# Softmax of a two-sample decoder layer: dividing by the row sums after the attend instead of before the transposes

## The chip, the cores and the metric

The kernel runs on one Trainium2 chip, on all 8 of its cores. Each core computes two of the 16 samples by itself; no core waits for another. The time is device microseconds of the slowest core, from the launch's first to its last instruction on the device. A core has five engines that run side by side and each take their instructions in order: TensorE (PE, matmuls and transposes), VectorE (DVE), ScalarE (ACT), GpSimd (POOL) and SyncE (SP), which issues transfers.

## What is computed

Each sample is 128 rows (tokens) of 256 numbers. Everything is float32. In short:

```
x = x + self_attention(layernorm(x))                 # 16 heads of 16, causal
x = x + cross_attention(layernorm(x), ctx)           # 16 heads of 16, with biases, no mask
y = layernorm(x)
for l in range(2):
    h = shift_token(y); q, k, v = split(h @ wqkv[l]) # 8 heads of 64
    q, k = rotary(l2norm(q)*qs, l2norm(k)*ks)
    y = y + causal_softmax(8 q k^T) v @ wo[l]        # one window of 128
    h = layernorm(shift_token(y)) * g + b
    a, g = split(h @ w1[l] + b1[l]); y = y + (a * gelu(g)) @ w2[l] + b2[l]
x = x + y
```

## The kernel before

All weights are loaded once at the start by transfers that SyncE issues in a written order; the first weights (`w_self`) are issued by ScalarE's queue at the same time. Both samples go through the same steps. A long text, `ORDER`, names every step with its sample, and each engine executes its part of these steps exactly in that order (`follow`). So what an engine does next is fixed by hand, and an instruction at the head of a queue that waits holds everything of both samples behind it. Semaphores carry the dependences.

Each sample has four PSUM banks of 512 columns: S[0], S[1] ("scores"), T ("transposes") and O ("outputs"). Phases are SELF, CROSS, LOCAL0 and LOCAL1. The 16 heads of the wide phases are handled as four quads of four heads, the 8 heads of a local phase as two quads: quad j holds the heads 2t + j. The steps of attention are, for each quad:

- *scores*: matmuls into the quad's bank; in SELF and the local phases a matmul in bfloat16 first writes the causal mask (`add_masks`, L357);
- *maximum* (`quad_max`, L576) on VectorE, negated, one number for each head and row. In the local phases `scale_max` (L586) multiplies it by the inverse norm;
- *exponentials* (L745) on ScalarE, one for each head, which also give the row sum `rsum`;
- *row sums* (`reciprocals`, L592) on VectorE, 4 numbers a row;
- *normalise probabilities* (L812) on GpSimd: all 4 x 128 probabilities of a row by their reciprocals;
- *transposes* (L402) on TensorE, four, and *read transposes* (L598 on VectorE in the wide phases, L753 on ScalarE in the local ones);
- *attend* (L412, L422): values times transposed probabilities, so that the result comes out transposed, with heads along the partitions. In the wide phases quad j fills the strip of partitions 32j to 32j+31 of S[0] with four matmuls; a float32 matmul is two instructions in the trace;
- *read outputs* (L760, ScalarE, or L606 with the bias of the values in CROSS), *output projection* (L436) and *add* (L616).

Then follow the layer norm's steps *statistics* (L526, L528), *deviations* (L805, L807 on GpSimd), *normalise* (L547), in the MLP also *shift* (L469), *transpose hidden* (L474), *hidden rows*, *first layer* (L488), *gates* (L791, ScalarE's Gelu), *gated* (L681) and *second layer* (L496). Exponential and Gelu need different function tables of ScalarE; a load is placed automatically before the first instruction that needs the other table. Identity, mask and shift matrices are loaded from memory. TensorE begins with 12 matmuls on zeros (L503).

## Time and profile before

| | before |
|---|---|
| time, median of 3 runs (lowest to highest) | 172.78 us (172.78 to 173.35) |
| profiled execution: its own time | 170.18 us |
| profiled execution: span of the slowest core | 168.5 us |
| spans of the eight cores | 165.0 to 168.5 us |
| TensorE busy, of the span | 141.4 us, 84% |
| VectorE / ScalarE / GpSimd busy | 87.4 / 73.3 / 66.0 us |

The profile is of one execution; between its span and its time lie 1.7 us outside the first and last instruction. Busy times are sums over instructions of one engine, counted once where they overlap. A timeline row has the start in us from the span's start, the length in us, the engine, the line in the kernel, the operation, what it writes and reads with partitions and elements, the count of instructions merged in the row, and in brackets how long the engine had been idle and who released it.

### The profile page before, as it was taken

The numbers are of one execution on the slowest core, as the hardware profiler recorded it, in microseconds if no ns is written. First come the engines' busy times: TensorE is split into PE (matmuls) and PEld (weight loads), VectorE is DVE, ScalarE is ACT, GpSimd is POOL, SyncE is SP. The second block draws the span as 40 slices with busy tenths as digits, with TensorE's granted clock in tenths as the row PEclk, the third lists the DMA queues.
The fourth block names the chain that finished last, engine by engine and source line by source line (L and its number), as shares of the span: only waits on it lengthen the run. The fifth ranks groups of instructions, "written<-read, shape, count | busy, mean of one in ns | idle before, by whom it ended". The sixth has DMA issues, their size and how long they took to land.

```text
span 168.5 us, 3188 instructions; the slowest of 8 cores (165.0 to 168.5 us)
## 1 busy us (share of the span) xinstructions
PE 141.4 (84%) x924; PEld 105.7 (63%) x924; DVE 87.4 (52%) x216; ACT 73.3 (43%) x275; POOL 66.0 (39%) x95
## 2 busy tenths in 40 slices
PE   6979689997898998767785999999965958599993
PEld 5866558885767753434464887776433647498971
DVE  1031759726887729996413263195397402326321
ACT  3022799221996022318962061342318883134410
POOL 5120249923468213996523020048071635231000
PEclk9999999999999999999999699999998799969999
DMA  5898399999820000000000000000000000000001
GB/s 74 239 263 154 80 290 346 300 338 350 334 76 6 0 2 0 0 4 0 0 0 0 4 0 0 0 6 0 2 0 0 0 0 4 0 0 0 6 25 37
DMA packets 6448, 12.39 MB, mean 73 GB/s; under 512 B 1740, under 2 KB 5024, under 8 KB 5920
## 3 DMA queue, kind: packets, MB, share of 16 engines
q1 hardware_dynamic: 5888, 11.40, 21.9%
q10 hardware_dynamic: 544, 0.79, 2.2%
q8 instruction: 8, 0.13, 0.3%
q14 instruction: 8, 0.07, 0.1%
HBM read 11.92 MB, written 0.26 MB: 72 GB/s over the span
## 4 chain that ended last, share of the span: by engine, by line
PE 41%; DVE 15%; ACT 14%; issue 12%; POOL 10%; DMA 4%; DVEq 1%; SPq 0%; POOLq 0%; ACTq 0%
ACT probs L745 11%; PE scores L488 8%; PE outputs L496 7%; PE transposes L436 6%; POOL probs L812 4%; DVE negmax L576 4%; DMA X<-in_x 4%; PE scores L322 3%; PE transposes L488 2%; PE scores L380 2%; POOL rstd L807 2%; DVE pT L638 2%; PE scores L436 2%; PE scores L412 2%; DVE ra L636 2%
## 5 line engine op out<-in xcount | busy, mean ns | idle before, releaser
L812 POOL TENSOR_TENSOR probs<-probs,rec 128x512 f32<-128x512 f32 x24 | 24.9, 1041 | 26.1 <-DVE rec L592 26.1
L488 PE MATMUL scores<-hT,w 128*128 128x128 f32 x128 | 17.5, 286 | 0.7 <-DVE hid L681 0.7
L488 PEld LDWEIGHTS scores<-hT,w 128*128 128x128 f32 x128 | 16.5, 201 | 2.1 <-issue 1.8
L322 PE MATMUL scores<-w_qkv,xL 128*128 128x512 f32 x32 | 14.8, 599 | 0.9 <-ACT xL L716 0.9
L745 ACT ACTIVATE probs<-scores,negmax,rn 128x128 f32<-128x128 f32 x32 | 14.2, 460 | 1.0 <-DVE negmax L586 0.8
L745 ACT ACTIVATE probs<-scores,negmax 128x128 f32<-128x128 f32 x32 | 11.5, 416 | 6.2 <-DVE negmax L576 6.1
L854 POOL TENSOR_TENSOR rn<-ss,minus_half 128x8 f32<-128x8 f32 x8 | 13.4, 1671 | 1.2
L576 DVE TENSOR_REDUCE negmax<-scores 128x4 f32<-128x512 f32 x16 | 10.8, 688 | 4.7 <-PE outputs L380 3.2
L852 POOL TENSOR_SCALAR ss<-ss 128x8 f32<-128x8 f32 x8 | 3.6, 448 | 22.2 <-DVE ss L622 22.2
L496 PE MATMUL outputs<-w,hid 128*128 128x256 f32 (+1 forms) x48 | 11.8, 387 | 0.0
L436 PE MATMUL transposes<-wo_loc,oT 128*128 128x256 f32 x32 | 10.1, 472 | 1.1 <-ACT oT L760 1.1
L592 DVE RECIPROCAL rec<-rsum 128x4 f32<-128x4 f32 x24 | 4.2, 174 | 13.0 <-ACT probs L745 12.6
L402 PE MATMUL scores<-ident,probs 128*128 128x128 f32 x64 | 9.7, 279 | 1.1 <-POOL probs L812 1.0
L791 ACT ACTIVATE gate<-scores,b 128x128 f32<-128x128 f32 x16 | 5.7, 367 | 10.3 <-PE scores L488 8.6
L322 PEld LDWEIGHTS scores<-w_qkv,xL 128*128 128x128 f32 x32 | 5.8, 190 | 6.6 <-issue 6.6
L402 PEld LDWEIGHTS scores<-ident,probs 128*128 128x128 f32 x64 | 7.1, 141 | 4.4 <-issue 4.2
L496 PEld LDWEIGHTS outputs<-w,hid 128*128 128x128 f32 (+1 forms) x48 | 8.5, 189 | 2.2 <-issue 1.3
L766 ACT ACTIVATE probs<-scores 128x512 f32<-128x512 f32 x8 | 4.8, 600 | 11.4 <-PE scores L322 11.4
L503 PE MATMUL transposes<-warm 128*128 128x256 f32 x24 | 8.0, 508 | 1.6 <-DVE warm L689 1.6
L436 PEld LDWEIGHTS transposes<-wo_loc,oT 128*128 128x128 f32 x32 | 7.2, 237 | 2.7 <-issue 1.6
L681 DVE SCALAR_TENSOR_TENSOR hid<-scores,b,gate 128x128 f32<-128x128 f32 x16 | 5.3, 348 | 6.2 <-ACT gate L791 6.2
L322 PE MATMUL outputs<-w_qkv,xL 128*128 128x512 f32 x16 | 8.2, 639 | 0.0
(137 smaller groups left out, 312.9 us busy)
## 6 DMA issues: line engine op xcount, KB each, us to landing
w_qkv<-in_w_qkv SPq DMA_DIRECT2D x2, 1536.0 KB, 16.5
w<-in_w SPq DMA_DIRECT2D x2, 1386.0 KB, 20.2
w<-in_w SPq DMA_DIRECT2D x2, 640.0 KB
wo_loc<-in_wo_loc SPq DMA_DIRECT2D x2, 512.0 KB, 17.5
w_cross<-in_w_cross SPq DMA_DIRECT2D x1, 768.0 KB, 10.1
w_self<-in_w_self ACTq DMA_DIRECT2D x1, 512.0 KB, 6.8
X<-in_x SPq DMA_DIRECT2D x2, 128.0 KB, 4.4
w_self<-in_w_self ACTq DMA_DIRECT2D x1, 256.0 KB, 7.1
```

Of the source, the lines that this page charges most:

```text
L322: last = pe.matmul(bank[:, at:at + width], xT[:, k, :], w[:, k, lo:lo + width], start=k == 0, stop=k == KT - 1)
L402: last = pe.transpose(m.banks[j][:, h * P:(h + 1) * P], m.probs[j][:, h, :], ident[:])
L436: last = pe.matmul(bank[:, 0:D], m.oT[:, t, :], w[:, t, :], start=t == 0, stop=t == tiles - 1)
L488: last = pe.matmul(bank[0:n, at:at + P], w_1[l][:, k, col:col + n], m.hT[:, k, :], start=k == 0, stop=k == KT - 1)
L496: last = pe.matmul(m.O[:, 0:D], m.hid[f][0:nf, :], w_2[l][0:nf, f, :], start=f == 0, stop=f == FT - 1)
L503: pe.matmul(samples[0].T[:, 0:2 * P], warm[:, 0:P], warm[:], start=True, stop=True)
L576: dve.tensor_reduce(m.negmax[j][:], m.banks[j][:].rearrange("p (h c) -> p h c", h=QUAD), AX.X, ALU.max, negate=True).then_inc(m.s_negmax_r ...
L681: dve.scalar_tensor_tensor(m.hid[f][0:nf, :], bank[0:nf, 0:P], b_1[0:nf, l, 0, f:f + 1], m.gate[f % 2][0:nf, :], ALU.add, ALU.mult).then_i ...
L745: last = act.activation(m.probs[j][:, h, :], m.banks[j][:, h * P:(h + 1) * P], ACT.Exp, scale=scale, bias=m.negmax[j][:, h:h + 1], accum_o ...
L791: act.activation(m.gate[f % 2][0:nf, :], bank[rows, at:at + P], ACT.Gelu, bias=b_1[rows, l, 1, f:f + 1]).then_inc(m.s_gate_ready, 1)
L812: pool.tensor_tensor(m.probs[j][:], m.probs[j][:], m.rec[j][:].unsqueeze(2).broadcast_to([P, QUAD, P]), ALU.mult).then_inc(m.s_normed, 1)
L854: pool.tensor_tensor(rn, ss, minus_half[:, 0:HEADS], ALU.pow).then_inc(m.s_rn_ready, 1)
```

## The change

1. **Probabilities stay unnormalised.** *Normalise probabilities* is gone; transposes wait for the exponentials alone. Instead *spread sums* (GpSimd) copies each head's row sum over as many columns as the head has output columns (16, or 64 in the local phases), *transpose sums* (TensorE) turns that round into PSUM, *reciprocals* (VectorE) now takes 128x256 numbers from PSUM, and *read outputs* (VectorE in all phases) multiplies the attend's result by them. Their place is the first half of the buffers `probs[0]` and `probs[1]`.
2. **Attend by pairs of quads** in the wide phases, the matmuls of the two quads alternating.
3. **Local heads by tile.** A local quad now holds four neighbouring heads (two tiles of outputs), so that attend, sums, reciprocals, read outputs and output projection go in two halves. Local scores are in the banks T and O, and their masks are a step of its own (*local masks*) ahead of the scores, after the values have been read.
4. **The bias of the cross values** is multiplied through the output weights once (*fold bias*, *read fold*) and added with the output bias, instead of at *read outputs*.
5. **Constants on chip.** Identity, mask and shift come from pattern instructions on GpSimd. The weights `w_self` are issued by SyncE after both X.
6. **Table loads by hand-placed steps** (*gelu ahead*, *exp ahead*): a one-column Gelu or Exp ahead of the stage.
7. **A new `ORDER`.** For the first local stage around the sum into Y:

```
before
0: add 2; 1: read transposes 2 1; 0: add bias 2, shift 0, statistics 3; 1: attend 2; 0: deviations 3;
1: read outputs 2; 0: normalise 3, transpose hidden 0; 1: output projection 2; 0: hidden rows 0, first layer 0 0
after
0: add 2; 1: transpose sums 2 0; 0: add bias 2; 1: read transposes 2 1; 0: shift 0; 1: attend 2 0;
0: statistics 3; 1: transpose sums 2 1, reciprocals 2 0; 0: deviations 3; 1: attend 2 1, read outputs 2 0;
0: gelu ahead 0; 1: reciprocals 2 1, local output projection 2 0; 0: normalise 3; 1: read outputs 2 1;
0: transpose hidden 0; 1: local output projection 2 1; 0: hidden rows 0, first layer 0 0
```

At the start the transposes and projections of sample 0 come ahead of those of sample 1.

```diff
...
+        m["rsum"] = sb(f"rsum_{s}", [P, 2 * HEADS])
+        m["sums"] = sb(f"sums_{s}", [P, INNER])
+        m["rec"] = [t[:].rearrange("p h c -> p (h c)")[:, 0:D] for t in m.probs[0:2]]
...
 
             sp.dma_start(samples[0].X[:], a["x"][0]).then_inc(samples[0].s_x_in, 16)
             sp.dma_start(samples[1].X[:], a["x"][1]).then_inc(samples[1].s_x_in, 16)
-            sp.dma_start(ident[:], a["c_ident"]).then_inc(ld_ident, 16)
-            sp.dma_start(b_cols[:], a["b_cols"]).then_inc(ld_biases, 16)
+            sp.dma_start(w_self[:, :, 0:2 * D], a["w_self"][:, :, 0:2 * D]).then_inc(ld_self, 16)
+            sp.dma_start(w_self[:, :, 2 * D:], a["w_self"][:, :, 2 * D:]).then_inc(ld_self_v, 16)
             for m in samples:
                 sp.dma_start(m.C[:], a["ctx"][m.s]).then_inc(m.s_c_in, 16)
-            sp.dma_start(own[:], a["c_own"]).then_inc(ld_mask, 16)
-            sp.dma_start(mask[:], a["c_mask"]).then_inc(ld_mask, 16)
             sp.dma_start(w_cross[:], a["w_cross"]).then_inc(ld_cross, 16)
             sp.dma_start(wo_self[:], a["wo_self"]).then_inc(ld_self_out, 16)
             sp.dma_start(wo_cross[:], a["wo_cross"]).then_inc(ld_cross_out, 16)
...
                 for t in range(IT):
                     for j in range(2):
                         rows = slice(j * DH, (j + 1) * DH)
-                        last = pe.matmul(m.S[j][:, t * P:(t + 1) * P], m.qTl[rows, t, :], m.kTl[rows, t, :],
+                        last = pe.matmul((m.T, m.O)[j][:, t * P:(t + 1) * P], m.qTl[rows, t, :], m.kTl[rows, t, :],
                                          start=False, stop=t == IT - 1)
                         if t == IT - 1:
                             last.then_inc(m.s_scores, 1)
...
             def transpose_probs(m, phase, j):
-                pe.wait_ge(m.s_normed, BEFORE[phase] + j + 1)
+                pe.wait_ge(m.s_probs_ready, BEFORE[phase] + j + 1)
                 for h in range(QUAD):
                     last = pe.transpose(m.banks[j][:, h * P:(h + 1) * P], m.probs[j][:, h, :], ident[:])
                 last.then_inc(m.s_pT_bank, 1)
...
             def attend_pairs(phase, m, j):
 
-                pe.wait_ge(m.s_pT_ready, BEFORE[phase] + j + 1)
+                pe.wait_ge(m.s_pT_ready, BEFORE[phase] + 2 * j + 2)
                 values = m.V if phase == SELF else m.Vc
-                rows = slice(j * GROUP, (j + 1) * GROUP)
                 for t in range(KT):
                     for e in range(2):
-                        last = pe.matmul(m.S[0][rows, t * P:(t + 1) * P], values[:, e, t * P:(t + 1) * P][:, rows],
-                                         m.pT[j][:, 2 * t + e, :], start=e == 0, stop=e == 1)
+                        for g in (2 * j, 2 * j + 1):
+                            rows = slice(g * GROUP, (g + 1) * GROUP)
+                            last = pe.matmul(m.S[0][rows, t * P:(t + 1) * P], values[:, e, t * P:(t + 1) * P][:, rows],
+                                             m.pT[g][:, 2 * t + e, :], start=e == 0, stop=e == 1)
                 last.then_inc(m.s_av_bank, 1)
 
-            def attend_local(phase, m):
+            def attend_local(phase, m, j):
+
                 pe.wait_ge(m.s_v_ready, 1 + phase)
-                pe.wait_ge(m.s_pT_ready, BEFORE[phase] + QUADS[phase])
-                for t in range(IT):
-                    for j in range(2):
-                        h = 2 * t + j
-                        last = pe.matmul(m.O[j * DH:(j + 1) * DH, t * P:(t + 1) * P], m.Vl[:, h * DH:(h + 1) * DH],
-                                         m.pT[j][:, t, :], start=True, stop=True)
+                pe.wait_ge(m.s_pT_ready, BEFORE[phase] + j + 1)
+                for i in range(QUAD):
+                    half, t, h = i % 2, i // 2, QUAD * j + i
+                    last = pe.matmul(m.S[j][half * DH:(half + 1) * DH, t * P:(t + 1) * P], m.Vl[:, h * DH:(h + 1) * DH],
+                                     m.pT[j][:, i, :], start=True, stop=True)
                 last.then_inc(m.s_av_bank, 1)
+
+            def transpose_sums(m, phase, j=0):
+
+                pe.wait_ge(m.s_sums_ready, OT_AFTER[phase] + j)
+                if phase <= CROSS:
+                    pe.wait_ge(m.s_pT_ready, BEFORE[phase] + 2)
+                else:
+                    pe.wait_ge(m.s_pT_ready, BEFORE[phase] + j + 1)
+                bank, to = (m.S[1], 0) if phase <= CROSS else ((m.S[0], D), (m.T, 0))[j]
+                for t in range(KT):
+                    at = (KT * j + t) * P
+                    last = pe.transpose(bank[:, to + t * P:to + (t + 1) * P], m.sums[:, at:at + P], ident[:])
+                last.then_inc(m.s_sums_bank, 1)
...
+            def project_out_local(m, phase, j):
+                pe.wait_ge(ld_loc_out[phase - LOCAL0], 16)
+                pe.wait_ge(m.s_oT_ready, OT_AFTER[phase] + j)
+                if j == 0:
+                    pe.wait_ge(m.s_probs_ready, BEFORE[phase] + 2)
+                for t in (2 * j, 2 * j + 1):
+                    last = pe.matmul(m.O[:, 0:D], m.oT[:, t, :], wo_loc[phase - LOCAL0][:, t, :], start=t == 0, stop=t == IT - 1)
+                if j == 1:
+                    last.then_inc(m.s_proj_bank, 1)
+
+            def fold_bias(m):
+
+                pe.wait_ge(ld_biases, 16)
+                pe.wait_ge(ld_cross_out, 32)
+                pe.wait_ge(m.s_kc_ready, KT)
+                for t in range(KT):
+                    last = pe.matmul(m.T[:, 0:D], b_cols[:, 2, t:t + 1].broadcast_to([P, P]), wo_cross[:, t, :], start=t == 0, stop=t == KT - 1)
+                last.then_inc(fold_bank, 1)
...
-            def reciprocals(m, phase, j):
-                i = BEFORE[phase] + j
-                dve.wait_ge(m.s_probs_ready, i + 1)
-                dve.reciprocal(m.rec[j][:], m.rsum[j][:]).then_inc(m.s_rec_ready, 1)
+            def reciprocals(m, phase, j=0):
+
+                dve.wait_ge(m.s_sums_bank, OT_AFTER[phase] + j)
+                if phase >= LOCAL0 and j == 0:
+                    dve.wait_ge(m.s_av_bank, 2 * phase + 1)
+                sums = m.S[1][:, 0:D] if phase <= CROSS else (m.S[0][:, D:2 * D], m.T[:, 0:D])[j]
+                dve.reciprocal(m.rec[j], sums).then_inc(m.s_rec_ready, 1)
...
-            def cross_outputs(m, phase):
-
-                if phase != CROSS:
-                    return
-                dve.wait_ge(m.s_av_bank, AV_AFTER[CROSS])
-                for t in range(KT):
-                    dve.tensor_scalar(m.oT[:, t, :], m.S[0][:, t * P:(t + 1) * P], b_cols[:, 2, t:t + 1], None,
-                                      ALU.add).then_inc(m.s_oT_ready, 1)
+            def read_outputs(m, phase, j=0):
+
+                dve.wait_ge(m.s_rec_ready, OT_AFTER[phase] + j)
+                dve.wait_ge(m.s_av_bank, 2 * phase + (2 if phase <= CROSS else j + 1))
+                dve.tensor_tensor(m.oT[:].rearrange("p t c -> p (t c)")[:, j * D:(j + 1) * D], m.S[j][:, 0:D], m.rec[j],
+                                  ALU.mult).then_inc(m.s_oT_ready, 1)
+
+            def read_fold(m):
+
+                dve.wait_ge(fold_bank, 1)
+                dve.tensor_tensor(b_all[:], m.T[:, 0:D], b_o[:], ALU.add).then_inc(folded, 1)
...
+            act.dma_start(own[:], a["c_own"]).then_inc(ld_own, 16)
+            act.dma_start(b_cols[:], a["b_cols"]).then_inc(ld_biases, 16)
             act.wait_ge(warm_set, 1)
-            act.activation(table[:], warm[:, 0:1], ACT.Exp)
+            act.activation(table[:, 0:1], warm[:, 0:1], ACT.Exp)
+
+            def gelu_ahead(m, l):
+                act.activation(table[:, 1 + l:2 + l], warm[:, 0:1], ACT.Gelu)
+
+            def exp_ahead(m, l):
+                act.activation(table[:, 1 + DEPTH + l:2 + DEPTH + l], warm[:, 0:1], ACT.Exp)
...
+            def local_exponentials(phase, m, j):
+                for half in range(2):
+                    act.wait_ge(m.s_max_scaled, BEFORE[phase] - BEFORE[LOCAL0] + half + 1)
+                    for t in (2 * j, 2 * j + 1):
+                        h = 2 * t + half
+                        last = act.activation(m.probs[j][:, h - QUAD * j, :], (m.T, m.O)[half][:, t * P:(t + 1) * P], ACT.Exp,
+                                              scale=m.rn[:, 0, h:h + 1], bias=m.negmax[half][:, t:t + 1], accum_out=m.rsum[:, h:h + 1])
+                return last
...
-            def normalise_probs(m, phase, j):
-                i = BEFORE[phase] + j
-                pool.wait_ge(m.s_rec_ready, i + 1)
-                pool.tensor_tensor(m.probs[j][:], m.probs[j][:],
-                                   m.rec[j][:].unsqueeze(2).broadcast_to([P, QUAD, P]), ALU.mult).then_inc(m.s_normed, 1)
+            def spread_sums(m, phase, j=0):
+
+                if phase <= CROSS:
+                    pool.wait_ge(m.s_probs_ready, BEFORE[phase] + QUADS[phase])
+                    pool.tensor_copy(m.sums[:, 0:D].rearrange("p (h r) -> p h r", r=QK_DIM),
+                                     m.rsum[:].unsqueeze(2).broadcast_to([P, 2 * HEADS, QK_DIM])).then_inc(m.s_sums_ready, 1)
+                else:
+                    pool.wait_ge(m.s_probs_ready, BEFORE[phase] + j + 1)
+                    mine = slice(QUAD * j, QUAD * (j + 1))
+                    pool.tensor_copy(heads(m.sums[:])[:, mine, :],
+                                     m.rsum[:, mine].unsqueeze(2).broadcast_to([P, QUAD, DH])).then_inc(m.s_sums_ready, 1)
...
+            pool.memset(ones[:], 1.0).then_inc(const_set, 1)
+            pool.memset(zeros[:], 0.0).then_inc(const_set, 1)
             pool.memset(minus_half[:], -0.5).then_inc(const_set, 1)
+            pool.wait_ge(const_set, 3)
+            pool.affine_select(ident[:], ones[:], [[-1, P]], ALU.is_equal, 0.0, base=0, channel_multiplier=1).then_inc(ident_set, 1)
+            pool.affine_select(mask_16[:], zeros[:], [[-1, P]], ALU.is_ge, MASKED, base=0, channel_multiplier=1).then_inc(mask_set, 1)
             for m in samples:
                 clear(m)
-            pool.wait_ge(const_set, 1)
-            follow({"deviations": deviations, "normalise probabilities": normalise_probs,
+            pool.affine_select(shift[:], ones[:], [[-1, P]], ALU.is_equal, 0.0, base=1, channel_multiplier=1).then_inc(shift_set, 1)
...
```

## Rows read from the trace of the kernel before

**Rows 1.** Stages: window, us, PE, PEld, DVE, ACT, POOL busy (instructions); clock, DMA.
```profile
16.00:61.00 45.00, 39.89 (x343) 31.72 (x343) 30.94 (x74) 25.95 (x140) 23.09 (x36) 1.00 0.61 202
61.00:92.00 31.00, 22.98 (x135) 13.15 (x134) 19.62 (x44) 15.37 (x48) 17.88 (x19) 1.00 0.00 1
92.00:117.00 25.00, 24.52 (x141) 19.86 (x142) 12.57 (x34) 7.10 (x17) 6.67 (x8) 0.93 0.01 2
117.00:145.00 28.00, 20.67 (x124) 12.84 (x123) 12.59 (x30) 15.53 (x47) 12.19 (x14) 0.94 0.00 1
```

**Rows 2.** Timeline of the start, TensorE and VectorE: start us, us, what.
```profile
1.61 7.95 PE L503 MATMUL transposes<-warm 128*128 128x256 f32 x24 [1.61 <-DVE warm L689]
...
8.09 0.43 DVE L526 BATCH_NORM_STATS2 bn<-X 128x6 f32<-128x256 f32 x1 [3.82 <-DMA X<-in_x]
...
10.69 0.41 PE L308 MATMUL transposes<-ident,xn 128*128 128x128 f32 x2 [0.91 <-DVE xn L547]
...
15.12 0.59 PE L357 MATMUL scores<-mask,ident 128*128 128x512 bf16 x2 [0.21 <-issue]
```

**Rows 3.** Groups of instructions by shape: count | busy us, mean ns | idle before; last, one line's durations.
```profile
L812 POOL TENSOR_TENSOR probs<-probs,rec 128x512 f32<-128x512 f32 x24 | 24.9, 1041 | 26.1 <-DVE rec L592 26.1
...
L592 DVE RECIPROCAL rec<-rsum 128x4 f32<-128x4 f32 x24 | 4.2, 174 | 13.0 <-ACT probs L745 12.6
...
L817 POOL MEMSET V<- 128x512 f32 x2 | 1.1, 526 | 0.0
...
L636 DVE TENSOR_TENSOR ra<-scores,rots 128x512 f32<-128x512 f32 x8 | 5.4, 680 | 0.0
...
L638 DVE TENSOR_TENSOR pT<-scores,rots 128x256 f32<-128x256 f32 x16 | 5.9, 412 | 0.0
...
L586 DVE TENSOR_TENSOR negmax<-negmax,rn x8: 161/164/484, 76.7 to 133.9; 128x4 f32<-128x4 f32 x8
```

**Rows 4.** Transposes of probabilities as a group; then attends in the timeline of TensorE.
```profile
L402 PE MATMUL scores<-ident,probs 128*128 128x128 f32 x64 | 9.7, 279 | 1.1 <-POOL probs L812 1.0
...
25.24 1.69 PE L412 MATMUL scores<-pT,V 128*32 128x128 f32 x16
...
83.70 1.09 PE L422 MATMUL outputs<-pT,Vl 128*64 128x128 f32 x16 [0.82 <-ACT pT L753]
```

**Rows 5.** Timeline of both local stages: TensorE, VectorE and ScalarE.
```profile
72.70 0.59 PE L357 MATMUL scores<-mask,ident 128*128 128x512 bf16 x2 [0.21 <-DVE kTl L666]
...
73.22 1.16 PE L394 MATMUL scores<-kTl,qTl 64*128 64x128 f32 x16
...
80.74 0.18 DVE L592 RECIPROCAL rec<-rsum 128x4 f32<-128x4 f32 x1
...
85.95 1.97 PE L436 MATMUL transposes<-wo_loc,oT 128*128 128x256 f32 x8 [0.57 <-ACT oT L760]
...
88.02 0.42 DVE L616 TENSOR_TENSOR Y<-transposes,Y 128x256 f32<-128x256 f32 x1 [2.41 <-PE transposes L436]
...
91.19 0.35 DVE L547 TENSOR_SCALAR xn<-Y,mv,rstd 128x128 f32<-128x128 f32 x1 [1.23 <-POOL rstd L807]
...
92.01 0.62 PE L474 MATMUL transposes<-ident,xn 128*128 128x128 f32 x2 [1.74 <-DVE xn L547]
...
92.42 3.41 PE L436 MATMUL transposes<-wo_loc,oT 128*128 128x256 f32 x8
...
95.66 1.05 PE L488 MATMUL scores<-hT,w 128*128 128x128 f32 x8
...
131.95 0.47 ACT L745 ACTIVATE probs<-scores,negmax,rn 128x128 f32<-128x128 f32 x1
...
148.23 1.91 PE L488 MATMUL scores<-hT,w 128*128 128x128 f32 x8
```

**Rows 6.** Timeline: a table load of ScalarE, and the MLP on TensorE.
```profile
99.06 1.13 PE L488 MATMUL scores<-hT,w 128*128 128x128 f32 x8 [0.31 <-DVE hid L681]
...
127.59 1.28 ACT L745 ACT_TABLE_LOAD   x1
```

259 lines of the change are left out of this document (132 added, 127 removed).

## The prediction

> **What bounds the kernel now.** First the spans of the cores: they end within 3.5 us of each other (the table above), so the slowest may speak for all. Then the busy time by stage, which is where the reader should look longest [rows 1]. From 16 to 61 us (self and cross attention of both samples) TensorE is busy for 39.9 of 45 us: this stretch is set by matmul work and order. From 92 to 117 us it is busy for 24.5 of 25: the first MLP is nothing but matmuls. From 61 to 92 and from 117 to 145 us it is busy for 23.0 of 31 and 20.7 of 28, and no other engine is fuller: these two local-attention stages are chains of latency that go from engine to engine. So a change gains in the dense stages by less matmul time, and in the local stages only by a shorter chain.
>
> The chain of a local stage is read in order of time [rows 5]. For sample 0 the scores end at 74.4 us, its last exponential at 80.7 (the reciprocal then starts), and the first MLP matmul at 95.7. From last exponential to MLP that is 14.9 us. In the second local stage sample 0's eighth exponential ends at 131.95 + 0.47 = 132.4 us, and the MLP starts at 148.2: 15.8 us. TensorE idles in these chains, and what follows it runs at the lower of its two clock levels: 8 output-projection instructions take 3.4 us from 92.4, where the same 8 take 2.0 at 85.95, so 1.4 us more.
>
> **The start.** The warming matmuls last from 1.6 to 9.5 us and the next matmul starts then; the masks of sample 0 come at 15.1 [rows 2]. In between TensorE waits 0.91 us for the rows of sample 1 and does its two transposes (0.3) and its four value instructions (1.0, at 0.25 for an instruction that streams 256 columns, eight of which take 1.97 in [rows 5]). The new order does not begin before the warming ends, which is unchanged, and does sample 0's projections first; but it puts sample 1's two pairs of transposes ahead of the scores. VectorE waited for X of sample 1 until 8.1; the weights now follow both X in one queue instead of racing them from a second, so sample 1 is normalised in time. 0.9 + 1.0 less 0.3 for hand-overs that appear elsewhere: I put the start at -1.5 us. GpSimd gets three pattern instructions and two fills ahead of its first deviation. The nearest row is the 128x512 fill at 526 ns [rows 3]; even at twice that each, five take 5 us and, with the fills that were there, all are done by about 9 us. Below, nothing: the warming is the gate.
>
> **Probabilities left unnormalised.** 24 GpSimd multiplies of 1041 ns and 24 small reciprocals of 174 ns go [rows 3]. TensorE waited 1.0 us for the former at the scores banks [rows 4], and I count that as gained. Added on GpSimd are 12 spreads of 128x256: between half the 526 ns of a 512-wide fill and the 1041 ns of the 512-wide multiply [rows 3]; I take 0.6, off the path, since the transposes and copies of the probabilities run beside them. Added on TensorE are 24 transposes of sums; a transpose costs about 0.11 to 0.13 (two take 0.41 in [rows 2], one alone 0.28 in [rows 4]), 0.9 us of them in the dense stages, and the bias fold, four instructions of 256 columns, another 0.9.
>
> **Attend by pairs.** Four-matmul attends into one 32-row strip take 1.69 us for 16 instructions; the local attend, which alternates strips, takes 1.09 for 16 [rows 4]. The new order alternates two strips. At best each pair saves the difference of 0.6, at worst nothing; I take 0.5 for each of 8 pairs, near the local row: -4.1 us. Dense stages together: -4.1 + 0.9 + 0.9 - 1.0 = -3.3 us.
>
> **The wide reciprocal** is the number that decides. Twelve reciprocals of 128x256 replace the small ones, each followed by a multiply like the two-input row of 128x256, 412 ns [rows 3]; the copies of outputs go. No row has a wide reciprocal. Lower bound: what that multiply costs, 0.42 us. Upper: 128x512 takes 680 and 128x256 takes 412, so 1.05 ns an element over a base of 144. The reciprocal of 4 elements takes 174 ns, 30 above that base: 7.5 ns an element, 144 + 256 x 7.5 = 2.07 us. But a multiply of 4 elements has a median of 164 ns [rows 3], so a base of 160; over that the reciprocal has 14 ns for 4 elements, 3.5 each, 1.06 us. I take 1.7 us, nearer the first: it is the base from which the costs of wide instructions rise, and the wide one is asked for.
>
> The page "VectorE: DVE Perf Modes" of the Trainium skill, section "First, the fixed hardware budget", says that Reciprocal runs as an iterative divide with a repeat count of 8. The small reciprocals here (174 against 164 ns) allow a repeat but don't prove one; by that rule of the Trainium skill the sum would be rival (c)'s, below.
>
> **The local chain after.** From the last exponential of sample 0 on: transposes (four), copy and attend of the first half end about 1.3 us later. The estimate is from the chain before: from the reciprocal at 80.74 to the attend at 83.70, less the GpSimd multiply and the wait for ScalarE, which had sample 1's exponentials in front of the copy and no longer has. Then VectorE does reciprocal, multiply, reciprocal, multiply: 2 x (1.7 + 0.42 + 0.2 of hand-over) = 4.6 us. Half a projection is 1.0 with its hand-over (half of 1.97). From the start of the sum into Y to the end of the statistics it is 88.02 to 89.96 (91.19 less the wait of 1.23), 1.9 us [rows 5]. That makes 8.8. Here the new order puts reciprocal, multiply and reciprocal of sample 1 ahead of sample 0's normalise on VectorE: 2 x 1.7 + 0.42 + 0.3 = 4.1 us, where before that engine only waited 1.23 us for GpSimd (91.19). From normalise to its transposes is 0.8 (91.19 to 92.01), transposes and the reading of them 1.0, and between them stands sample 1's half projection at the lower clock, half of 3.41 less what it overlaps: 1.4. The MLP starts 16.1 us after the last exponential, against 14.9 and 15.8. So +1.2 and +0.3 us. The masks of the local scores go ahead of the queries' and keys' last copies: 0.5 us less from keys to scores (masks at 72.70, scores at 73.22) in each stage [rows 5]. The price is that the values are projected earlier, in a gap where TensorE waits for VectorE; without the gap it would be four instructions of 512 columns, twice 4 x 0.22 to 0.25, so 1.8 to 2.0 us.
>
> **Table loads ahead.** 1.28 us each. The one at 127.59 stands directly before the exponentials, so -1.3. Those of the gates are largely covered: TensorE had two more tiles to do and then idled only 0.31, at 99.06 [rows 6]. I take 0.35 in each MLP.
>
> **Sum** in the profiled execution: start -1.5, dense -3.3, first local +1.2 - 0.5 = +0.7, first MLP -0.35, second local +0.3 - 0.5 - 1.3 = -1.5, second MLP -0.35. Together -6.3 us: span 168.5 to 162.2, that execution 170.2 to 163.9. The median of the three runs is 172.8, 2.6 above the profiled execution; the same 6.3 off it gives 166.5 us.
>
> **Rivals.**
> (a) Cheap wide reciprocals, 0.42 us. Each local chain holds four (two of its own, two of sample 1's), so 8 x 1.28 = 10.2 us less: 156.3. For: 174 against 164 ns is a small difference. Against: the reciprocal is dearer than the multiply although it reads one tensor.
> (b) Slower than before: VectorE's queue becomes the bound of the dense stage. It is busy 30.9 of 45 us there [rows 1] and takes on four reciprocals and multiplies, 4 x 2.12 = 8.5, in a stage that shall be 3.3 shorter; each stands in order ahead of the other sample's maxima and copies of 0.6. If all four are uncovered the time is 166.5 + 8.5 = 175.0. It decides from three uncovered on. Against: 5 us of small operations leave that queue.
> (c) Eight passes an element. At 1.05 ns for each pass that is 8.4 ns, 144 + 2150 = 2.29 us; eight on the path by 0.59 more is +4.7: 171.2. For: one reading of the small row gives 7.5 ns. Against: the other gives 3.5. It is also what the rule of the Trainium skill cited above ("VectorE: DVE Perf Modes", same section) would make of the time.
> (d) The pairs don't run beside each other, since their strips are 32 wide and not 64: +4.1, 170.6. For: the 16 instructions of 1.69 are two attends of different strips, and gain little by it. Against: there the strip changes once, not at each matmul.
>
> **Chances.** Forecast (reciprocal of 1.2 to 2.1 us, so 162 to 170) 0.46; (a) 0.17; (c) 0.13; (d) 0.07; (b) 0.13; a start made later by GpSimd's pattern instructions 0.04. The range 156 to 172 takes in (a) at its price, (c) and (d), and leaves (b) out. About 0.5% is what a measurement of this kernel can tell from no change. Faster by more than that, below 171.9: 0.46 + 0.17 + 0.13 + 0.07 less 0.04 for the parts of (c) and (d) that end above it: 0.79. Within it 0.07 (those, and half of a late start), slower 0.14.
>
> **What would show it.** In the profile after: RECIPROCAL of 128x256 near 1.7 us; 16 attend instructions near 1.1 us in self and cross; masks of sample 0 near 13.6 us; no table load just before the exponentials; VectorE between statistics and normalise of sample 0 busy with sample 1's reciprocals instead of waiting; last exponential to MLP near 16 us. Wrong would make it a reciprocal outside 1.2 to 2.1 us, a first matmul later than 9.5, or TensorE idle for over 8 us between 16 and 58.

## The result, and the profile after

The changed kernel takes **174.28 us** (median of 20 runs, 172.77 to 185.23), the kernel before, run beside it, 172.34 us (20 runs, 169.44 to 181.57). The ratio is **1.0194, 95% interval 1.0159 to 1.0229**: slower by 1.9%, where 166.5 us and a gain were forecast. In some runs of most kernels here a core or a die is held back by a lower clock: the ratios, and the medians called undisturbed below, leave those runs out; the other medians and the ranges don't. The profiled execution of the changed kernel took 174.12 us (span 172.6), that of before 170.18 (168.5), so the traces differ by 4.1 us and the medians by 1.9. The eight cores of the changed kernel's trace run the same instructions and take from 167.5 us (mean granted clock 0.98) to 172.6 us (0.951); the time is that of the last of them.

The stages of the changed kernel, with the columns of [rows 1]. The last three rows are windows cut around the entries to the MLP: the first entry in the kernel before, then both in the changed kernel:

```profile
16.00:61.00 45.00, 36.21 (x351) 28.14 (x348) 36.17 (x62) 25.05 (x137) 8.37 (x24) 1.00 0.62 197
61.00:92.00 31.00, 25.56 (x139) 15.83 (x140) 22.70 (x41) 15.41 (x49) 13.68 (x17) 0.94 0.00 1
92.00:117.00 25.00, 22.12 (x135) 18.99 (x135) 13.60 (x33) 5.81 (x17) 4.27 (x7) 0.86 0.01 2
117.00:145.00 28.00, 24.22 (x129) 15.06 (x127) 18.58 (x34) 15.04 (x47) 10.23 (x13) 0.94 0.00 1
...
83.00:104.00 21.00, 17.32 (x119) 14.78 (x120) 6.96 (x23) 8.33 (x22) 5.15 (x8) 0.92 0.00 1
...
83.00:104.00 21.00, 15.90 (x90) 13.03 (x87) 13.20 (x25) 7.04 (x23) 3.87 (x8) 0.76 0.00 1
137.00:156.00 19.00, 14.34 (x88) 11.33 (x88) 12.70 (x23) 7.06 (x22) 4.52 (x8) 0.82 0.00 1
```

From 16 to 61 us TensorE lost 3.7 us of work against [rows 1], and VectorE gained 5.2: the two are now equally full at 36.2 of 45. Around the MLP entries the granted clock is 0.76 and 0.82; in the first of these windows the kernel before had 0.92.

The groups by shape, as [rows 3]: the wide reciprocal, its multiply, the two attends, GpSimd's spread of the wide phases.

```profile
L643 DVE RECIPROCAL probs<-scores 128x256 f32<-128x256 f32 x8 | 14.0, 1756 | 0.2 <-PE scores L452 0.2
L655 DVE TENSOR_TENSOR oT<-scores,probs 128x256 f32<-128x256 f32 x12 | 5.1, 422 | 1.4 <-DVE probs L643 1.4
...
L428 PE MATMUL scores<-pT,Vc 128*32 128x128 f32 x64 | 4.1, 275 | 0.0
L428 PE MATMUL scores<-pT,V 128*32 128x128 f32 x64 | 3.7, 275 | 1.3 <-DVE pT L649 1.3
...
L876 POOL COPY sums<-rsum 128x256 f32<-128x256 f32 x4 | 1.6, 400 | 35.2 <-ACT probs L804 35.2
```

So the price that the forecast called decisive was right (1.75 us for 1.7), and so was the multiply's. What was wrong first of all is what they cost where they stand. In the dense stage, VectorE and TensorE in order of time:

```profile
25.41 1.76 DVE L643 RECIPROCAL probs<-scores 128x256 f32<-128x256 f32 x1 [0.18 <-PE scores L452]
27.09 0.63 DVE L649 COPY pT<-transposes 128x512 f32<-128x512 f32 x1
27.63 0.68 DVE L649 COPY pT<-outputs 128x512 f32<-128x512 f32 x1
...
24.89 0.41 PE L452 MATMUL scores<-ident,sums 128*128 128x128 f32 x2 [1.04 <-POOL sums L876]
26.11 1.07 PE L428 MATMUL scores<-pT,V 128*32 128x128 f32 x16
28.45 1.07 PE L428 MATMUL scores<-pT,V 128*32 128x128 f32 x16 [1.27 <-DVE pT L649]
```

The attend of 16 takes 1.07 us (1.69 in [rows 4]), but the next one waits 1.27 us, because the copy it needs stands behind the reciprocal in VectorE's queue. The first local chain:

```profile
81.87 0.69 DVE L624 TENSOR_REDUCE negmax<-transposes 128x4 f32<-128x512 f32 x1 [1.38 <-PE outputs L409]
...
83.81 1.76 DVE L643 RECIPROCAL probs<-scores 128x256 f32<-128x256 f32 x1
86.08 1.75 DVE L643 RECIPROCAL probs<-transposes 128x256 f32<-128x256 f32 x1
92.21 1.76 DVE L643 RECIPROCAL probs<-scores 128x256 f32<-128x256 f32 x1
94.49 1.75 DVE L643 RECIPROCAL probs<-transposes 128x256 f32<-128x256 f32 x1
96.15 0.25 DVE L593 TENSOR_SCALAR xn<-Y,mv,rstd 128x128 f32<-128x128 f32 x1
...
86.42 2.04 PE L472 MATMUL outputs<-wo_loc,oT 128*128 128x256 f32 x4 [2.18 <-DVE oT L655]
94.82 1.10 PE L472 MATMUL outputs<-wo_loc,oT 128*128 128x256 f32 x4 [1.93 <-DVE oT L655]
97.32 1.92 PE L472 MATMUL outputs<-wo_loc,oT 128*128 128x256 f32 x4
99.04 1.91 PE L534 MATMUL scores<-hT,w 128*128 128x128 f32 x8
```

All four reciprocals stand where the forecast put them, and sample 0's normalise behind sample 1's two. But TensorE idles 2.18 and 1.93 us for them, and then runs at its lower level: half projections of 2.04 and 1.92 us beside one of 1.10, a first-layer block of 1.91 where [rows 5] has 1.05.

Seven places of sample 0 give the account. First the kernel before, where [rows 5] lacks them, then the changed kernel (transposes of the Y rows, local scores, last second layer):

```profile
58.43 0.41 PE L308 MATMUL transposes<-ident,Y 128*128 128x128 f32 x2
105.45 0.38 PE L308 MATMUL transposes<-ident,Y 128*128 128x128 f32 x2
123.70 1.16 PE L394 MATMUL scores<-kTl,qTl 64*128 64x128 f32 x16
162.92 2.95 PE L496 MATMUL outputs<-w,hid 128*128 128x256 f32 x12
```

```profile
60.55 0.41 PE L314 MATMUL transposes<-ident,Y 128*128 128x128 f32 x2 [1.46 <-DVE Y L593]
73.63 0.34 PE L409 MATMUL transposes<-kTl,qTl 64*128 64x128 f32 x1 [1.38 <-DVE kTl L720]
110.10 0.38 PE L314 MATMUL transposes<-ident,Y 128*128 128x128 f32 x2
129.07 0.34 PE L409 MATMUL transposes<-kTl,qTl 64*128 64x128 f32 x1 [0.52 <-ACT qTl L843]
153.35 1.41 PE L534 MATMUL scores<-hT,w 128*128 128x128 f32 x8
166.94 2.95 PE L542 MATMUL outputs<-w,hid 128*128 128x256 f32 x12
```

| stretch, sample 0 | before | after | difference | forecast |
|---|---|---|---|---|
| start and dense stages, to the Y rows | 58.43 | 60.55 | +2.1 | -4.8 |
| to the local scores | 14.79 | 13.08 | -1.7 | -0.5 |
| to the first layer | 22.44 | 25.41 | +3.0 | +1.2 |
| first MLP, to the next Y rows | 9.79 | 11.06 | +1.3 | -0.35 |
| to the second local scores | 18.25 | 18.97 | +0.7 | -0.5 |
| to the second first layer | 24.53 | 24.28 | -0.25 | -1.0 |
| to the end of the last second layer | 17.64 | 16.54 | -1.1 | -0.35 |
| sum | | | +4.0 | -6.3 |

The first row has two parts. Up to sample 0's masks it is -0.3 us (14.82 for 15.12), where -1.5 was forecast; from there to the Y rows it is +2.4, where -3.3 was forecast.

### The profile page after: what moved, and what is told of

It reads as the page before. It is cut to its first block, busy times and chain, and to the rows that moved or that the text cites. A ratio compares the mean times of both kernels' runs of the same rounds, so it can differ in the third digit from the quotient of the medians.

```text
span 172.6 us, 3284 instructions; the slowest of 8 cores (167.5 to 172.6 us)
## 1 busy us (share of the span) xinstructions
PE 143.3 (83%) x952; PEld 107.0 (62%) x952; DVE 107.6 (62%) x212; ACT 71.3 (41%) x272; POOL 46.0 (27%) x88
## 4 chain that ended last, share of the span: by engine, by line
PE 52%; DVE 25%; issue 10%; ACT 8%; POOL 2%; DVEq 1%; ACTq 0%; POOLq 0%
PE scores L534 9%; DVE probs L643 8%; PE scores L328 7%; PE outputs L472 6%; ACT probs L804 5%; PE outputs L542 5%; PE transposes L549 5%; DVE negmax L624 4%; DVE pT L649 2%; PE scores L417 2%; PE transposes L534 2%; PE transposes L409 2%; PE outputs L328 2%; PE scores L463 2%; PE scores L501 1%
## 5 line engine op out<-in xcount | busy, mean ns | idle before, releaser
L472 PE MATMUL outputs<-wo_loc,oT 128*128 128x256 f32 x32 | 12.6, 534 | 7.8 <-DVE oT L655 7.8
L534 PEld LDWEIGHTS scores<-hT,w 128*128 128x128 f32 x128 | 17.6, 214 | 1.0 <-issue 0.7
L643 DVE RECIPROCAL probs<-scores 128x256 f32<-128x256 f32 x8 | 14.0, 1756 | 0.2 <-PE scores L452 0.2
L472 PEld LDWEIGHTS outputs<-wo_loc,oT 128*128 128x128 f32 x32 | 8.0, 276 | 9.7 <-issue 8.7
L923 POOL TENSOR_TENSOR rn<-ss,minus_half 128x8 f32<-128x8 f32 x8 | 13.4, 1671 | 1.2
L876 POOL COPY sums<-rsum 128x256 f32<-128x256 f32 x4 | 1.6, 400 | 35.2 <-ACT probs L804 35.2
L815 ACT ACTIVATE probs<-transposes,negmax,rn 128x128 f32<-128x128 f32 x16 | 7.3, 465 | 6.8 <-DVE negmax L634 6.8
L417 PEld LDWEIGHTS scores<-ident,probs 128*128 128x128 f32 x64 | 8.1, 152 | 2.8 <-issue 2.2
L829 ACT ACTIVATE probs<-scores 128x512 f32<-128x512 f32 x8 | 4.8, 597 | 10.6 <-PE scores L328 9.5
L624 DVE TENSOR_REDUCE negmax<-scores 128x4 f32<-128x512 f32 x8 | 5.2, 686 | 5.9 <-PE outputs L396 5.8
L676 DVE TENSOR_REDUCE ss<-probs 128x8 f32<-128x512 f32 x8 | 5.4, 678 | 5.0 <-ACT probs L829 5.0
L549 PEld LDWEIGHTS transposes<-warm 128*128 128x128 f32 x24 | 6.5, 275 | 3.0 <-issue 1.6
```

What stands on the lines that cost most here:

```text
L417: last = pe.transpose(m.banks[j][:, h * P:(h + 1) * P], m.probs[j][:, h, :], ident[:])
L472: last = pe.matmul(m.O[:, 0:D], m.oT[:, t, :], wo_loc[phase - LOCAL0][:, t, :], start=t == 0, stop=t == IT - 1)
L534: last = pe.matmul(bank[0:n, at:at + P], w_1[l][:, k, col:col + n], m.hT[:, k, :], start=k == 0, stop=k == KT - 1)
L549: pe.matmul(samples[0].T[:, 0:2 * P], warm[:, 0:P], warm[:], start=True, stop=True)
L624: dve.tensor_reduce(m.negmax[j][:], bank[:].rearrange("p (h c) -> p h c", h=QUAD), AX.X, ALU.max, negate=True).then_inc(m.s_negmax_ready, 1)
L643: dve.reciprocal(m.rec[j], sums).then_inc(m.s_rec_ready, 1)
```

## The experiments

Each time is a median over 4 to 10 runs; ratios are to the kernel before, run on the same chip beside it. Theory **Q**: the wide reciprocals stand uncovered in VectorE's queue, and the idle behind them costs TensorE its clock. The rival **O** puts the loss on the new order.

The times are few and come from different chips, so the table adds what the traces say: lengths of sample 0's stretches in us, the middle of the eight cores of each trace. They begin at the masks, since the 12 warming matmuls (24 instructions) ahead of them take anything from 6.8 to 8.5 us on different cores. "Whole" runs from the masks to the start of the last second layer.

| kernel | masks to Y rows | local scores to first layer | whole |
|---|---|---|---|
| before | 43.31 | 21.50 | 146.87 |
| changed | 45.72 | 24.88 | 150.62 |
| copies everywhere | 42.83 | 19.45 | 135.16 |
| copies in the dense stage | 42.84 | 24.88 | 147.94 |
| copies in the local stages | 45.75 | 19.44 | 138.11 |
| filled | 45.75 | 24.10 | 147.18 |
| filled, copies in the dense stage | 42.83 | 24.10 | 144.20 |
| another order | 45.73 | 21.54 | 157.72 |
| strips apart | 46.17 | 24.88 | 151.30 |
| small reciprocals | 43.59 | 19.84 | 136.77 |
| small, order changed | 42.50 | 19.45 | 135.30 |
| the same, tables put back | 42.50 | 19.44 | 137.26 |
| the same, strips apart | 43.62 | 19.44 | 136.84 |
| before, filled | 43.30 | 21.33 | 145.35 |

**Copies in place of the reciprocals**, everywhere, then in the dense stage alone, then in the local stages alone.

```diff
-                dve.reciprocal(m.rec[j], sums)
+                dve.tensor_copy(m.rec[j], sums)          # or only if phase <= CROSS, or only if phase > CROSS
```

> All twelve wide reciprocals become wide copies of the transposed sums (the division by the row sums is left out: the outputs are multiplied by the sums). A copy should cost about the 0.42 us of the wide multiply instead of 1.75, so 16 us of VectorE's work go. Theory Q (the reciprocals stand uncovered in VectorE's queue, in the dense stage as well as in the local ones, and the idle they cause costs TensorE its upper clock in the out-projections and the first layer): 10 to 16 us less than the changed kernel, 158 to 164 us. Rival O (the new order and its other waits lose the time, the reciprocals are covered in the dense stage): at most 8 x 1.33 = 10.6 us less, and nothing before 60 us; 164 us or more, with sample 0's transposes of Y rows still near 60.5 us.

> Copies instead of reciprocals only in self and cross attention (four of twelve; the division is left out there). Q: four times up to 1.33 us come back, 3 to 5.3 us (169 to 171 us), and the transposes of Y rows of sample 0 come at 56 to 58 us instead of 60.5. O: less than 1.5 us.

> Copies instead of reciprocals only in the two local stages (eight of twelve; the division is left out there). Q: all eight are on the path, 10.6 us, and some clock comes back in the out-projections and the first layer: 9 to 13 us less, 161 to 165 us. O: 5 to 10.6 us less and the lower clock stays.

These three kernels leave the division out. Everywhere: 157.33 us, ratio 0.9116 (0.9057 to 0.9175), 17 us less than the changed kernel, even more than Q said. Local alone: 160.58 us (undisturbed 159.94), ratio 0.929 (0.92 to 0.9381): about 14 less, again beyond Q's bound. Dense alone: 176.43 us, five runs spread from 171.17 to 182.80 and with no interval, so the time decides nothing. Its trace does: the transposes of the Y rows come at 58.60 us instead of 60.55 (Q said 56 to 58), and from the masks on 2.9 us earlier in the middle of the cores.

The dense reciprocals cost 45.72 - 42.83 = 2.9 us of the 5.3 they are dearer than copies (0.42). The times of the two clearer runs say the same less sharply: 160.58 - 157.33 = 3.25, undisturbed 2.6. The local ones cost 150.62 - 138.11 = 12.5 us, more than the 10.6 of eight times 1.33, so they can't be the whole of it. What comes on top is clock; the same half projections and first layer with local copies:

```profile
85.16 1.10 PE L472 MATMUL outputs<-wo_loc,oT 128*128 128x256 f32 x4 [0.84 <-DVE oT L655]
90.84 1.10 PE L472 MATMUL outputs<-wo_loc,oT 128*128 128x256 f32 x4 [0.60 <-DVE oT L655]
93.14 1.13 PE L534 MATMUL scores<-hT,w 128*128 128x128 f32 x8
```

Up to 83.8 us this trace is that of the changed kernel within 0.1 us. Then the waits of 2.18 and 1.93 us are 0.84 and 0.60, nothing falls to half rate, and the MLP starts 5.9 us earlier. O, which allowed 10.6 us at most and nothing ahead of 60 us, is out: with copies everywhere the transposes of the Y rows come at 57.76 us.

**TensorE's idle time filled**, with all reciprocals kept.

```diff
+            def fill(m, bank, count):
+                for _ in range(count):
+                    pe.matmul(m.S[bank][:, 0:D], warm[:, 0:P], warm[:], start=True, stop=True)
 # order, each local stage: 4 calls ahead of sample 0's first half projection,
 # 4 ahead of sample 1's, 2 ahead of sample 0's "transpose hidden"
```

> The changed kernel with idle TensorE time filled: in each local stage, while VectorE takes the four wide reciprocals, TensorE multiplies a tile of zeros into a free bank (4 calls of 256 columns ahead of sample 0's first half projection, 4 ahead of sample 1's, 2 ahead of the transposes of the hidden rows). Nothing that is used is changed. Theory K (the idle behind the reciprocals also costs the clock: half-rate projections, transposes and first layer behind it are 1 us each): the granted clock of 83 to 104 us returns to 1.0, 2.5 to 5 us less, 169 to 172 us. Rival N (the clock fell for another reason, or the half-rate work was off the path): within 1 us of the changed kernel, or slower by the filling.

170.97 us, ratio 0.9897 (0.9772 to 1.0021): 3.3 us less than the changed kernel, and 3.4 by the table. So with the clock held up the eight local reciprocals cost 147.18 - 138.11 = 9.1 us over copies, and the clock 3.4. The granted clock of the window from 83 to 104 us is 1.00 instead of 0.76:

```profile
83.00:104.00 21.00, 19.78 (x144) 15.65 (x141) 15.04 (x29) 8.22 (x25) 3.87 (x8) 1.00 0.00 1
...
94.10 1.99 PE L543 MATMUL scores<-warm 128*128 128x256 f32 x8
98.48 1.10 PE L475 MATMUL outputs<-wo_loc,oT 128*128 128x256 f32 x4
99.55 1.13 PE L537 MATMUL scores<-hT,w 128*128 128x128 f32 x8
```

The useless work removes no wait for VectorE; what it changes is that the projections and the first layer run at full rate. (The trace shown is that of one core, 1.8 us behind before its first filling, so 99.55 must not be held against 99.04.) From the local scores to the first layer it takes 24.10 us instead of 24.88, and from there to the last second layer 64.23 instead of 66.95.

**Both together**, filled and with dense copies (the division left out there), to have the dense price with a steady clock.

> The changed kernel with TensorE's idle time filled (171.0 us), and with wide copies instead of reciprocals in self and cross attention alone (the division is left out there). This repeats the copy-in-the-dense-stage test with the clock held up. The pair copies everywhere / copies in the local stages differed by 3.25 us of the 5.3 that four reciprocals cost over copies. The same is expected here: 167.5 to 168.5 us. If the dense reciprocals only mattered with cheap local ones: above 170 us.

169.13 us (166.55 to 171.48), ratio 0.9761 (0.9565 to 0.9958): the intervals of the two fillings overlap, so the time leaves the size open, and the median missed the forecast of 167.5 to 168.5 (undisturbed 166.98). In the traces the middle of the eight core spans goes from 167.45 to 164.35 us, and the whole from 147.18 to 144.20: 3.0 us, the dense price once more.

**Another order**: sample 1's reciprocals behind sample 0's normalise, in both local stages.

```diff
-    1: reciprocals 2 0; 0: deviations 3; 1: read outputs 2 0, reciprocals 2 1, local output projection 2 0;
-    0: normalise 3; 1: read outputs 2 1; 0: transpose hidden 0; 1: local output projection 2 1; 0: hidden rows 0
+    0: deviations 3, normalise 3, transpose hidden 0, hidden rows 0, first layer 0 0; 1: reciprocals 2 0,
+    read outputs 2 0; 0: gated 0 0; 1: reciprocals 2 1; 0: gated 0 1; 1: local output projection 2 0, read outputs 2 1
```

> The changed kernel with its reciprocals at full price, but in both local stages sample 1's two reciprocals, multiplies and half projections stand behind sample 0's normalise, transposes and first hidden rows in every queue. If the place in VectorE's order is what costs (two reciprocals ahead of sample 0's normalise, 4.1 us by the forecast, and the clock lost in that wait), sample 0's first layer starts 3.5 to 5 us earlier in each stage, and the total is 5 to 9 us less than the changed kernel (165 to 169 us). If the wait only moves (sample 1's hidden rows are then late at the end of sample 0's MLP, or gating is held up), less than 2 us.

(The diff names only the steps that move.) 180.70 us, ratio 1.0547 (1.0305 to 1.079): 6.4 us slower than the changed kernel, 7.1 by the table. Both guesses were of a gain, and both missed.

```profile
95.80 3.36 PE L536 MATMUL scores<-hT,w 128*128 128x128 f32 x16 [0.98 <-DVE hT L730]
107.30 1.16 PE L536 MATMUL transposes<-hT,w 128*106 128x128 f32 x4 [2.30 <-DVE hid L737]
108.68 5.19 PE L544 MATMUL outputs<-w,hid 128*128 128x256 f32 x12
```

The first layer does start 3.2 us earlier. The reciprocals then stand in the MLP, where TensorE otherwise works without a gap: it waits 2.30 us for a gated tile, and the second layer takes 5.19 us where 2.95 is usual. Neither of the two orders tried has a free place for the 1.75 us instructions; that of the change is the better. Whether a third has one was not tried.

**Attend pairs strip after strip**, first in the changed kernel, and at the end in the best one.

```diff
-                for t in range(KT):
-                    for e in range(2):
-                        for g in (2 * j, 2 * j + 1):
+                for g in (2 * j, 2 * j + 1):
+                    for t in range(KT):
+                        for e in range(2):
```

> The changed kernel with the matmuls of each attend pair issued strip after strip again instead of alternating. 16 instructions should take 1.5 to 1.7 us again instead of 1.07, so 0.5 us more at each of 8 pairs. If the dense stage is TensorE's, 3 to 4 us slower than the changed kernel (177 to 178 us). If it is VectorE's queue that sets it (theory Q), less than 2 us slower.

176.08 us (undisturbed 174.26, which is the changed kernel's 174.12 within the noise), ratio 1.0117 (1.0039 to 1.0195, beside 1.0194 on another chip): under Q's 2. The traces say it more finely: the attends take 5.5 and 5.0 us instead of 3.7 and 4.1, but from the masks to the Y rows the changed kernel needs 45.72 us and this one 46.17. 2.7 us of TensorE's work are worth 0.4 us. "TensorEngine Tiling (Array Packing)" of the Trainium skill, section "PSUM Bottleneck", warns that tiling speeds up the multiplying and not the emptying of PSUM. The trace agrees: with pairs, an attend waits 1.27 us for VectorE's copy of the transposed probabilities out of PSUM.

**The reciprocal taken of the row sums, then spread**: the result of the changed kernel by a cheaper way.

```diff
+            def invert(m, phase, j=0):                    # VectorE, 128x16 or 128x4
+                dve.reciprocal(m.rinv[:, part], m.rsum[:, part]).then_inc(m.s_inverted, 1)
-                dve.reciprocal(m.rec[j], sums)
+                dve.tensor_copy(m.rec[j], sums)
 # GpSimd spreads rinv in place of rsum
```

> The same result by another way: the reciprocal is taken of the row sums themselves (128x16 or 128x8, on VectorE, about 0.2 to 0.3 us by the rate of the wide one), GpSimd spreads the reciprocals, and behind the transposes stands a wide copy. Twelve small instructions more than in the kernel with copies everywhere, and one hop more ahead of each spread, which lies beside transposes and copies of the probabilities. Q: within 1.5 us of the kernel with copies everywhere, so faster than the kernel before by 5% or more. Rival: the small reciprocal, waiting for the last exponential with maxima of the other sample behind it, gives back 3 us or more.

160.34 us (undisturbed 159.25), ratio 0.9268 (0.9136 to 0.94). It beats the kernel before by 7%, but stands 3.0 us behind the copies (undisturbed 1.9, and 1.6 by the table), where 1.5 was Q's bound. The expectation's "128x8" was wrong, the local ones are 128x4:

```profile
L649 DVE RECIPROCAL rinv<-rsum 128x4 f32<-128x4 f32 x8 | 1.4, 172 | 0.9 <-ACT probs L821 0.8
L649 DVE RECIPROCAL rinv<-rsum 128x16 f32<-128x16 f32 x4 | 1.0, 246 | 0.0
...
24.92 0.41 PE L453 MATMUL scores<-ident,sums 128*128 128x128 f32 x2 [1.74 <-POOL sums L882]
34.20 0.41 PE L453 MATMUL scores<-ident,sums 128*128 128x128 f32 x2 [1.81 <-POOL sums L882]
83.58 0.41 PE L453 MATMUL transposes<-ident,sums 128*128 128x128 f32 x2 [1.23 <-POOL sums L887]
```

It is the extra hop that costs: TensorE now waits for the spread. **The same with four places of the order changed** aims at that:

```diff
-    0: transpose sums 0, transposes 0 2, reciprocals 0, transposes 0 3, read transposes 0 2, attend 0 0
+    0: transposes 0 2, transposes 0 3, read transposes 0 2, transpose sums 0, attend 0 0, ... reciprocals 0
 # "spread sums 2 1" ahead of sample 1's maxima; sample 1: "transpose sums 0" behind its attends;
 # start: sample 0's values projected and copied ahead of its context
```

> The kernel with small reciprocals and wide copies (160.3 us) with four places of its order changed: in self attention the transposes of the sums stand behind the transposes of the last probabilities (TensorE waited 1.74 and 1.81 us there for GpSimd's spread), the small reciprocal of the local second half stands ahead of the other sample's maxima (TensorE waited 1.2 us), and the values of sample 0 are projected and copied ahead of its context transposes. At best all of these waits go: 3 to 5 us less, 156 to 157.5 us. If what waits next (the wide copy and the multiply behind it) takes their place: within 1 us of 160.3.

**157.45 us, ratio 0.9161 (0.9065 to 0.9257)**: the best version, 9.7% below the changed kernel by the medians. The two waits of 1.74 and 1.81 us for the spread are 0.71 and 0.96 here. The masks of sample 0 come at 13.38 us instead of 14.82, but the place changed at the start has no part in that. First the changed kernel, then this one:

```profile
9.68 0.38 PE L314 MATMUL transposes<-ident,xn 128*128 128x128 f32 x2
14.82 0.59 PE L361 MATMUL scores<-mask,ident 128*128 128x512 bf16 x2 [0.61 <-ACT V L781]
...
8.29 0.38 PE L317 MATMUL transposes<-ident,xn 128*128 128x128 f32 x2
13.38 0.59 PE L364 MATMUL scores<-mask,ident 128*128 128x512 bf16 x2 [0.56 <-ACT cT L774]
```

From the first transposes, which wait for the end of the warming, it is 5.14 and 5.09 us. The warming was over 1.4 us earlier on this core, and the wait of 0.6 only passed from the values to the context.

**Two terms of the forecast in that kernel**: the table loads put back, and the strips apart.

> The kernel with small reciprocals and the changed places of its order (157.45 us), without the activations that load ScalarE's tables ahead. Each of three function changes (Gelu, Exp, Gelu) then loads its table at the first real activation, 1.28 us each. By the forecast: the load before the second stage's exponentials stands on the path, +1.3, and the two before the gates cost 0.35 each: +2.0, 159.5 us. Rival: the gates' loads are as uncovered as the exponentials', +3.8; or all are covered, below 158 us.

> The same kernel (157.45 us) with the matmuls of each attend pair strip after strip. With VectorE's queue relieved of the wide reciprocals, TensorE should set the dense stage, and 0.5 us at each of 8 pairs should come back as time: 3 to 4 us slower, 160.5 to 161.5 us. If VectorE's queue (maxima and copies of 0.69 us) sets the dense stage even then: less than 1.5 us.

Tables (the three activations ahead left out): 159.45 us, ratio 0.9338 (0.9237 to 0.944), +2.0 as forecast, by the table too; the second load stands at 122.22 us ahead of the exponentials, 1.28 us, and TensorE's waits behind the gates are 0.33 and 0.39. Strips: 159.48 us, ratio 0.9312 (0.9243 to 0.938), +2.0 where 3 to 4 were expected, and +1.5 by the table; each run of 32 instructions takes 2.46 us, and the two groups together 9.8 instead of 6.9. Of 2.9 us 1.5 to 2 are time now, against 0.4 with the wide reciprocals.

**The kernel before with its idle time filled.**

```diff
+    0: fill 0 4, normalise 3, transpose hidden 0          # and the same in the second local stage
```

> The kernel before with TensorE's wait ahead of sample 0's hidden rows (1.74 and 1.89 us) filled, in both local stages, with 4 calls of 256 columns on a tile of zeros into a free bank. If idle time there is what lowers the clock, sample 1's projection takes 2.0 us instead of 3.41 and 2.75, the first layer 1.05 instead of 1.91, and 2 to 3 us go (169.5 to 170.5 us where the kernel before has 172.5). If not: no change, or slower by what the filling overshoots.

```profile
93.20 1.99 PE L497 MATMUL scores<-warm 128*128 128x256 f32 x8
95.26 1.95 PE L439 MATMUL transposes<-wo_loc,oT 128*128 128x256 f32 x8
97.05 1.05 PE L491 MATMUL scores<-hT,w 128*128 128x128 f32 x8
```

The mechanism shows (1.95 us for the 3.41 of [rows 5]), and the whole is 1.5 us shorter by the table, but the time hardly moves: 171.12 us, ratio 0.9965 (0.9917 to 1.0014), no change that can be told. The forecast of 2 to 3 us was too much.

## Why the prediction was wrong, by its steps

- **"All four uncovered", rival (b), was the wrong thing to leave at 0.13.** The forecast put the dense reciprocals at nothing. They cost 2.9 us over copies. The argument against it, that 5 us of small operations leave the queue, counted a sum where an order mattered: at 25.41 one instruction of 1.76 us stands ahead of a copy for which TensorE waits. Rival (b) came out near the measured time (175.0), but by luck: its mechanism carries only about 3 of its 8.5 us.
- **The attend pairs**, -4.1: the step itself is right (1.07 us for 16), 2.7 us of work were saved against strips apart, but 0.4 became time. That is the largest single miss. The gain was put into a stage as if TensorE alone set it; the row that says TensorE 39.9 and VectorE 30.9 of 45 [rows 1] was read for now and not for the stage after.
- **The clock** is the missing term. The forecast saw the lower level, priced it once, in a projection, and took it as 1.4 us that were there before. Longer waits made the projections of both samples and the first layer half rate: 3.4 us by the filling, 3.3 by the medians. The first MLP, forecast at -0.35, is at +1.3.
- **GpSimd's waits**, -1.0: one wait of 1.04 us for GpSimd's spread took their place.
- **The start**, -1.5: -0.3. From the first transposes to the masks it is 5.14 us for 5.72, so the order gave 0.6. The rest is the warming, which the forecast called unchanged: it ended 0.3 us later in this trace, and the first matmul behind it came at 9.68, past the 9.5 that was named as a sign against the forecast. On four of the eight cores of the kernel before the same stretch is 5.2 us: the wait of 0.91, from which the gain was worked out, is 0.41 or 0.31 us or nothing there.
- **The local chain**: 17.9 us from last exponential (81.17) to MLP, where 16.1 was forecast. The four reciprocals are as costed. But the first one starts at 83.81, 1.3 us late, behind sample 1's scores on TensorE and sample 1's maxima on VectorE, and there is half-rate work around sample 0's second half projection (0.9); 0.4 came back in smaller terms.
- **The price of the reciprocal** was right: 1.75 for 1.7 us. 246 ns at 16 elements and 172 at 4 give 6.2 ns an element over a base of 147, so the first of the two readings of the small row was the nearer one. From 16 to 256 elements the rows give (1756 - 246) / 240 = 6.3 ns, six times the 1.05 of a copy or multiply. The rule of "VectorE: DVE Perf Modes" of the Trainium skill, section "First, the fixed hardware budget", a divide with a repeat count of 8, gave rival (c) an estimate of 2.29 us; 1.76 was measured, and the measurement decides.
- **Right** were also the table loads (+2.0 when put back), the chain's two pairs of reciprocals, and the sign in keys to scores, larger than forecast (-1.7). TensorE is idle for 7.3 us between 16 and 58, under the 8 that would have been a sign against the forecast, though VectorE's queue does hold this stage up.

In the traces the forecast is off by 10.3 us: 1.2 at the start, 5.7 from the masks to the Y rows and 3.4 behind them. Of the 5.7 the dense reciprocals are 2.9. The other 2.8 are pairs whose gain did not become time, and GpSimd's wait; how they share it was not tried one by one, and with small reciprocals the pairs are worth 1.1 us in this stretch. The 3.4 behind them are about what the clock cost; the first reciprocal of the first chain, 1.3 us late, is in them too, and the keys to scores took 1.2 off. By the medians the forecast is off by only 7.8: the kernel before ran 2.6 us above its profiled execution in the three runs that the forecast had, and the changed kernel 0.2 above its own.

Small slips in the working change nothing: 0.9 + 1.0 - 0.3 was entered as 1.5 and 8 x 0.5 as 4.1, and the last two chances should be 0.06 and 0.15 by their own terms.

## What to carry to other kernels

Before an operation is moved onto an engine, read what stands behind it in that engine's order: a long instruction costs its length wherever a short one behind it feeds the engine that is full. Take a reciprocal before the spreading, while it is small: twelve wide ones cost 17 us here, and the version with small ones, spread and copied, ended at 157.45 us beside 157.33 with no reciprocal at all (with its order fitted to it). And price each long new wait of TensorE twice, once for itself and once for the matmuls behind it that may run at half rate: here two waits of 1.8 to 2.2 us in each local stage went with half-rate work that cost 3.4 us in all, while waits of 0.84 and 0.60 went with none.

## What the runs showed of the hardware

- A reciprocal on VectorE takes 172, 246 and 1756 ns for 4, 16 and 256 elements a partition: 6.3 ns for each further element; a copy or a multiply of 256 takes 422.
- Alternating two 32-row strips brings 16 fp32 matmul instructions of 128 columns from 1.69 to 1.07 us; all 128 of them from 9.8 to 6.9.
- GpSimd's power of 128x8 takes 1671 ns and of 128x1 574; VectorE's reciprocals of 128x4 and 128x16 take 172 and 246.
- Multiplying zeros is enough to hold the granted clock at 1.00 from 83 to 104 us (0.76 without).
- The same 12 warming matmuls (24 instructions) take from 6.8 to 8.5 us on different cores, and all that follows shifts with them.
